# Row scatters spread over four attention steps with double-buffered rows, and the first expert tile's weights copied by VectorE

### What does this kernel compute?

```python
h = _layernorm(x) * (1 + ca) + sa
x = x + ga * attention(h)          # 16 heads of 8, causal, layer norm and Wo behind
h = _layernorm(x) * (1 + cb) + sb
bids = sigmoid(h @ conf_w.T + conf_b) * wealth
top_bids, chosen = top_k(bids, 2)
combine = sum(one_hot(chosen) * softmax(top_bids)[..., None], axis=2)
expert_out[e] = (silu(h @ gate_w[e].T) * (h @ up_w[e].T)) @ down_w[e].T
x = x + gb * sum_e(expert_out[e] * combine[..., e])
```

### Which lines change?

Each batch's eight scatters were gated to four units of exponentials in each of its steps 2 and 3 (two batches later). They are now gated to eight places in four steps in a row: three in step 3, two each in steps 0 and 1 of the next batch, one in its step 2. Since a batch's rows now stay in use for longer, rows and slots have two buffers, taken by batch parity, with one semaphore each. The last five scatters of batch 5 come after the last attention step, between the first expert tiles.

Four small tables of the routing move into a buffer that is free by then. In the last step the pad rows are set at its start instead of near its end. The Silu table is loaded before the last copy of attention values instead of behind it. The weights of the first expert tile are copied by VectorE at the end of its last attention step instead of by ScalarE ahead of its first tile; ScalarE's first copy is now that of tile 1.

```diff
--- before.py
+++ after.py
@@ -180,7 +180,7 @@
             sb(n, [P, TB]) for n in ("best1", "best2", "rank1", "rank2", "dbid", "edbid", "wsum", "wfirst"))
         slotf = sb("slotf", [P, 2, TB])
         pri = sb("pri", [P, NX])
-        rows = sb("rows", [P, TB, ROW])
+        rows = [sb(f"rows{i}", [P, TB, ROW]) for i in range(2)]
         xn2 = sb("xn2", [P, TB, E])
         h2T = sb("h2T", [P, S])
         st2 = sb("st2", [P, TB, 6])
@@ -197,7 +197,7 @@
         tok_i = sb("tok_i", [P, NT], I32)
         base_i = sb("base_i", [P, NX], I32)
         base = sb("base", [P, NX])
-        slots = sb("slots", [P, 2, TB], I32)
+        slots = [sb(f"slots{i}", [P, 2, TB], I32) for i in range(2)]
         slots_last = sb("slots_last", [P, 2, TB], I32)
         thr_i = sb("thr_i", [P, NT], I32)
         thr = sb("thr", [P, NT])
@@ -212,10 +212,6 @@
         full_base = sb("full_base", [P, NX])
         nfull = sb("nfull", [P, NX])
         nhead = sb("nhead", [P, NX + 1])
-        passed_by = sb("passed_by", [P, N2 * NX])
-        tile_used = sb("tile_used", [P, N2])
-        tile_row = sb("tile_row", [P, N2])
-        tile_e = sb("tile_e", [P, FTILES])
         tile_row_i = sb("tile_row_i", [P, FTILES], I32)
         tile_w_i = sb("tile_w_i", [P, FTILES], I32)
         dsc = [sb(f"dsc{i}", [P, 4]) for i in range(U)]
@@ -229,9 +225,9 @@
         taken_chain = sem("taken_chain")
         r_chain, ed_ready, slot_full, count_full = (
             sem("r_chain"), sem("ed_ready"), sem("slot_full"), sem("count_full"))
-        head_counted = sem("head_counted")
-        dispatch_ready, tiles_ready, dispatched, pads_out = (
-            sem("dispatch_ready"), sem("tiles_ready"), sem("dispatched"), sem("pads_out"))
+        head_counted, ew_first = sem("head_counted"), sem("ew_first")
+        dispatch_ready, tiles_ready, pads_out = sem("dispatch_ready"), sem("tiles_ready"), sem("pads_out")
+        dispatched = [sem(f"dispatched{i}") for i in range(2)]
         xg_in = [sem(f"xg_in{i}") for i in range(U)]
         xgT_full, xgT_ready, ew_ready, g_full, u_full, sg_ready, hh_ready = (
             sem("xgT_full"), sem("xgT_ready"), sem("ew_ready"), sem("g_full"), sem("u_full"), sem("sg_ready"),
@@ -283,6 +279,7 @@
         space_p = [probs[:, 1, :], 0]
         space_w = [probs[:, 0, :], 0]
         space_k = [kst_all[:].rearrange("p g j s -> p (g j s)").bitcast(F32), 0]
+        space_x = [xn[:].rearrange("p n e -> p (n e)"), 0]
         space_q = [qst_all[:].rearrange("p g j s -> p (g j s)").bitcast(F32), 0]
 
         def carve(space, *shape):
@@ -301,6 +298,7 @@
         sg, hh = ([carve(space_p, FF) for _ in range(2)] for _ in range(2))
         ew = [carve(space_w, 2, FF) for _ in range(2)]
         xgT = [carve(space_p, P) for _ in range(2)]
+        passed_by, tile_used, tile_row, tile_e = (carve(space_x, n) for n in (N2 * NX, N2, N2, FTILES))
         over_thr = passed_by[:, 0:NX * NT].rearrange("p (e i) -> p e i", e=NX)
         xg = [carve(space_k, ROW) for _ in range(U)]
         ysb = [carve(space_k, E) for _ in range(U)]
@@ -319,13 +317,18 @@
 
         def rows_of(b):
 
-            return rows_last if isinstance(b, int) and b == B - 1 else rows
+            return rows_last if b == B - 1 else rows[b % 2]
 
         yp = [probs[:, b // 4, b % 4 * 2 * TB * E:(b % 4 + 1) * 2 * TB * E].rearrange("p (k n e) -> p k n e", k=2, n=TB)
               for b in range(B)]
 
         def slots_of(b):
-            return slots_last if isinstance(b, int) and b == B - 1 else slots
+            return slots_last if b == B - 1 else slots[b % 2]
+
+        def dispatched_before(eng, b):
+
+            for i in range(2):
+                eng.wait_ge(dispatched[i], 16 * 2 * TB * len(range(i, b, 2)))
 
         passed = {e: sem(f"passed_{e}") for e in ("sp", "pe", "dve", "pool")}
 
@@ -352,6 +355,8 @@
         EARLY = 4
         FILL_LOAD, FILL_UNIT, FILL_MAX = 12, 4, 12
         LATER = {0: 4, 1: 5, 2: 6, 4: 7}
+        SCATTERS = ((3, 0), (3, 4), (3, 8), (0, 3), (0, 9), (1, 2), (1, 9), (2, 4))
+        IN_LAST = sum(g == G - 1 for g, _ in SCATTERS)
 
         def all_steps(step):
 
@@ -485,7 +490,7 @@
                 row = sp.value_load(padslots[0:1, e:e + 1], min_val=0, max_val=XROWS - P)
                 sp.dma_start(xd[bass.ds(row, P), :], padrows[:, e, :]).then_inc(pads_out, 16)
 
-            sp.wait_ge(dispatched, 16 * 2 * TB * FULL_B)
+            dispatched_before(sp, FULL_B)
             sp.wait_ge(t_full, UNITS * (STEPS - 2))
             sp.wait_ge(tiles_ready, 1)
             for j in range(N1):
@@ -495,7 +500,7 @@
                     pads_out_of(2 * (j - N1 + 7) + 1)
             sp.wait_ge(pads_out, 16 * (1 + NX))
             sp.wait_ge(tiles_ready, 2)
-            sp.wait_ge(dispatched, 16 * 2 * NT)
+            dispatched_before(sp, B)
             with sp.Fori(HEAD, TURNS - 1) as i:
                 for u in range(U):
                     tile_in(i, u)
@@ -954,7 +959,10 @@
             def gate_up(i, u):
                 j, par = U * i + u, u % 2
                 pe.wait_ge(xgT_ready, j + 1)
-                pe.wait_ge(ew_ready, j + 1)
+                if isinstance(i, int) and j == 0:
+                    pe.wait_ge(ew_first, 1)
+                else:
+                    pe.wait_ge(ew_ready, j)
                 if not (isinstance(i, int) and j < 2):
                     pe.wait_ge(hh_ready, j - 1)
                 for half, bank, full in ((0, psG, g_full), (1, psU, u_full)):
@@ -1252,6 +1260,7 @@
             high(1, q_full, qparts, q_hi)
             all_steps(step)
             h_norm(B - 2, (2, 3))
+            nc.scalar.preload_act_table(ACT.Silu)
             keep_values(B - 1, 3)
             L = B - 1
 
@@ -1299,11 +1308,9 @@
                         keep_weights(*at(i, u + 1))
                     silu(i, u)
 
-            nc.scalar.preload_act_table(ACT.Silu)
             act.wait_ge(ew_in, 16 * 12)
             act.wait_ge(tiles_ready, 1)
             act.wait_ge(pv_done, TB * (STEPS - 1))
-            keep_weights(0, 0)
             for j in range(N1):
                 if j == N1 - 1:
                     act.wait_ge(tiles_ready, 2)
@@ -1644,6 +1651,7 @@
                         maxima(*step_at(b, g, 2), 4)
                     if b == B - 1:
                         dve.wait_ge(head_counted, 1)
+                        dve.wait_ge(xT_full, B)
                         tiles_of(nfull)
                         running(nfull)
                     if there(b, g, 2):
@@ -1672,6 +1680,12 @@
                     if there(b, g, 2):
                         maxima(*step_at(b, g, 2), 10)
                 elif g == 3:
+                    if b == B - 1:
+                        dve.wait_ge(t_full, UNITS * (STEPS - 1))
+                        link(V.memset(padrows[:, :, 0:C_E0], 0.0))
+                        link(V.memset(padrows[:, :, C_E0], -1.0))
+                        link(V.memset(padrows[:, :, C_W0:], 0.0))
+                        V.tensor_copy(padrows[:, :, C_TOK], padtok[:]).then_inc(dispatch_ready, 1)
                     if there(b, g, 2):
                         maxima(*step_at(b, g, 2), 0)
                     if there(b, g, 1):
@@ -1695,17 +1709,21 @@
                         mean_var(st2, mv2, sr_chain, b - 1, rsr_ready)
                     if there(b, g, 2):
                         maxima(*step_at(b, g, 2), 6)
-                    if b == B - 1:
-                        dve.wait_ge(t_full, UNITS * (STEPS - 1))
-                        link(V.memset(padrows[:, :, 0:C_E0], 0.0))
-                        link(V.memset(padrows[:, :, C_E0], -1.0))
-                        link(V.memset(padrows[:, :, C_W0:], 0.0))
-                        V.tensor_copy(padrows[:, :, C_TOK], padtok[:]).then_inc(dispatch_ready, 1)
                     if there(b, g, 2):
                         maxima(*step_at(b, g, 2), 7)
                         maxima(*step_at(b, g, 2), 8)
                         maxima(*step_at(b, g, 2), 9)
                         maxima(*step_at(b, g, 2), 10)
+                    if b == B - 1:
+                        first_weights()
+
+            def first_weights():
+
+                dve.wait_ge(ew_in, 16 * 12)
+                dve.wait_ge(pv_done, TB * (STEPS - 1))
+                e = dve.value_load(tile_w_i[0:1, 0:1], min_val=0, max_val=NX - 1)
+                V.tensor_copy(ew[0].rearrange("p k f -> p (k f)"),
+                              gu_w[:, bass.ds(e, 1)].rearrange("p o k f -> p (o k f)")).then_inc(ew_first, 1)
 
             links = [0]
 
@@ -2027,8 +2045,8 @@
 
             def h_shift(b):
                 hold("pool", pool, h2_chain, b + 1)
-                if has_earlier(b) and rows_of(b) is rows:
-                    hold("pool", pool, dispatched, 16 * 2 * TB * b)
+                if 2 <= b < B - 1:
+                    pool.wait_ge(dispatched[b % 2], 16 * 2 * TB * (b // 2))
```

(73 more changed lines are left out.)

### Where does the old version spend its time?

How to read it: one execution, slowest core, us unless ns; L and a number is a source line. 1 busy time by engine, 2 the same in 40 slices (tenths; PEclk the granted TensorE clock), 3 DMA queues, 4 the chain that set the end, 5 groups by cost and what they waited for, 6 DMA issues and landing times.

```text
span 634.7 us, 16553 instructions
## 1 busy us (share of the span) xinstructions
PE 565.4 (89%) x5257; PEld 424.8 (67%) x5258; DVE 471.2 (74%) x1592; ACT 405.9 (64%) x716; POOL 244.1 (38%) x328
## 2 busy tenths in 40 slices
PE   5778999999898998998998987999888999999940
PEld 3455565666465565564564546999887999999930
DVE  5898787899797787796896863687765666667636
ACT  4425787878777786786786775686534655655612
POOL 5401301133723615416326243456554333343326
PEclk9597999999999898998998996999989999999975
DMA  4442668432333232322323011111321211111138
GB/s 125 132 121 70 176 173 224 130 110 74 95 93 93 82 93 72 103 77 71 106 82 93 3 36 27 40 44 53 103 78 53 53 50 50 42 50 50 40 124 289
DMA packets 61511, 56.82 MB, mean 90 GB/s; under 512 B 11156, under 2 KB 55572, under 8 KB 61444
## 3 DMA queue, kind: packets, MB, share of 16 engines
q1 hardware_dynamic: 56548, 44.88, 25.5%
q0 software_dynamic: 4320, 8.99, 4.3%
q10 hardware_dynamic: 576, 2.10, 0.8%
HBM read 36.92 MB, written 18.45 MB: 87 GB/s over the span
## 4 chain that ended last, share of the span: by engine, by line
PE 75%; DVE 6%; DMA 5%; issue 4%; ACT 3%; another core or an unknown queue 2%; SPq 2%; POOL 1%; ACTq 0%; POOLq 0%; DVEq 0%
PE psN L962 18%; PE psO L565 11%; PE psO L973 9%; PE psT L546 7%; PE psN L531 6%; PE psT L548 5%; PE psN L533 4%; PE psM L573 2%; ACT probs L1090 2%; DMA probs<-expert_out 2%; PE psM L591 2%; DVE negm L1408 1%; PE psM L614 1%; PE psM L596 1%
## 5 line engine op out<-in xcount | busy, mean ns | idle before, releaser
L1408 DVE TENSOR_REDUCE negm<-psN 128x1 f32<-128x512 f32 (+3 forms) x352 | 211.4, 634 | 49.6 <-PE psN L533 48.7
L1090 ACT ACTIVATE probs<-psT 128x512 f32<-128x512 f32 x320 | 179.6, 595 | 56.0 <-PE psT L548 41.0
L962 PE MATMUL psN<-probs 128*128 128x128 f32 x1136 | 142.2, 279 | 3.0 <-ACT probs L1283 2.3
L962 PEld LDWEIGHTS psN<-probs 128*128 128x128 f32 x1136 | 135.8, 196 | 3.6 <-issue 3.5
L546 PE MATMUL psT<-qst_all,kst_all 74*128 74x256 bf16 (+2 forms) x384 | 100.9, 281 | 13.4 <-ACT probs L1090 12.0
L2146 POOL DMA_INDIRECT expert_out<-kst_all,dest x71 | 69.2, 975 | 112.2 <-DVE kst_all L1914 107.6
L531 PE MATMUL psN<-kst_all,qst_all 74*128 74x256 bf16 (+2 forms) x384 | 102.2, 283 | 6.8 <-DVE negm L1408 4.1
L565 PE MATMUL psO<-probs,vaug 128*32 128x512 f32 (+3 forms) x1024 | 97.0, 458 | 0.1
L533 PE MATMUL psN<-kst_all,qst_all 117*128 117x128 bf16 x512 | 92.9, 225 | 0.0
L1283 ACT ACTIVATE probs<-gu_w 128x1024 f32 x71 | 74.9, 1056 | 25.4 <-PE psN L962 21.5
L1890 DVE TENSOR_TENSOR probs<-probs,psN 128x512 f32<-128x512 f32 x71 | 48.7, 686 | 53.0 <-PE psN L962 27.9
(11 more groups left out here) (241 smaller groups left out, 743.2 us busy)
## 6 DMA issues: line engine op xcount, KB each, us to landing
qst_all<-q_parts_dram SPq DMA_DIRECT2D x96, 96.0 KB
kst_all<-k_parts_dram SPq DMA_DIRECT2D x96, 96.0 KB
kst_all<-dispatched SPq DMA_DIRECT2D x71, 66.0 KB
q_parts_dram<-qparts SPq DMA_DIRECT2D x24, 128.0 KB, 2.4
k_parts_dram<-kparts SPq DMA_DIRECT2D x24, 128.0 KB, 1.8
xall<-in_x SPq DMA_DIRECT2D x8, 256.0 KB, 3.4
gu_w<-in_gateT SPq DMA_DIRECT2D x4, 512.0 KB, 5.1
gu_w<-in_upT SPq DMA_DIRECT2D x4, 512.0 KB, 4.9
```

What stands on the lines that cost most here:

```text
L962: mm = pe.matmul(bank[par][:, c * P:(c + 1) * P], ew[par][:, half, c * P:(c + 1) * P], xgT[par], start=True, stop=True)
L1090: nc.scalar.activation(probs[:, g % 2, 512 * u:512 * (u + 1)], psT[:, u % TBANKS, :], ACT.Exp, scale=SOFTMAX_SCALE).then_inc(exp_done, 1)
L1408: nc.vector.tensor_reduce(dst, src, axis=AX.X, op=ALU.max, negate=True).then_inc(nat_done, 1)
```

### How fast was the old version?

| | |
|---|---|
| time, median of 3 runs | 632.87 us (631.29 to 634.27) |
| profiled execution: time, span | 636.49 us, 634.7 us |
| TensorE busy, matmuls | 565.4 us, 89% of the span |
| VectorE, ScalarE, GpSimd busy | 74%, 64%, 38% |
| mean granted TensorE clock | 0.945 of full speed |
| last stretch of attention, first expert tile | 381 to 392 us of the span |

### What happened to the run time?

The edit saved 3.4% of the run time.

The kernel after takes 611.18 us (median of five runs, 610.79 to 612.94) against 632.87 us before: a ratio of 0.9662, 95% interval 0.9637 to 0.9687.

A forecast was written before the change was run, and what follows sets the result against it. TensorE was taken as the limit over the attention steps, with the hand-over to the experts setting the end. 632.87 less 2.34 (idle gap) less 0.9 (clock), scatters at zero, gave 629.6 us, range 626.3 to 633.6.

The forecast's parts named there:

- The spreading of the scatters: Attention steps: scatters only move, from eight places over two steps to eight over four; GpSimd far from full; priced at zero.
- A faster kernel: Whole kernel: faster by over 0.5%, chance 0.47; within 0.5%, chance 0.38; predicted 629.6 us.
- The second buffer: Attention, GpSimd: takes away the one wait of a GpSimd operation for a scatter, 2.5 us; no gain counted.
- The hand-over: Attention to experts: TensorE goes on right after the transposes, saving 2.34 us idle, plus 0.9 us of clock.
- The table load: Hand-over, ScalarE: the Silu table, 1.28 us, is loaded while ScalarE still waits for TensorE.
- the clock was counted as half regained: First gate and up products: 1.9 us lost to the clock, half counted back, 0.9 us, as it was 0.68 before the gap.
- The slower case: Scatters ahead of other GpSimd work delay next batch's loads or routing about 1 us in six batches, about 636 us; slower 0.15.

### Why was the prediction wrong?

The main cause of the 21.7 us: in the kernel before, GpSimd sent up to four scatters straight after one another, one every 1.27 us, because the slots that they needed were ready only at the end of step 2 (the third of a batch's four attention steps, numbered from 0). Each row of four in step 3 of batches 3 to 7 held up ScalarE's exponentials for 2.3 to 2.7 us, 12.2 us in five waits, and after these waits the granted clock of TensorE fell: it averaged 0.87 to 0.89 in four of the five steps, and 1.00 in the kernel after. The five steps together took 69.6 us before and 48.7 us after. Batch 2, whose row was as close, lost only 1.5 us (12.31 against 10.79). Putting four scatters of each batch of the kernel after back into a row in step 3, and nothing else, made the kernel 632.5 us, 0.4% under the kernel before (0.0 to 0.8%); with three in a row it took 620.2 us.

- **The spreading of the scatters was priced at zero.** This step failed: by the run with four put back (632.5 us against 611.2, or 0.996 of the kernel before against 0.966) it is worth 19 to 21 us. It rested on three readings: no wait of TensorE named a scatter, only one GpSimd operation waited for one, and GpSimd had slack. All three were true and none bears on the question, since the harm of a scatter did not run through a semaphore of its own. The list of TensorE's waits held the harm, as 12.0 us in 12 waits for exponentials, 9.3 of them right behind the five waits above. Had one asked in turn what the exponentials waited for, these five would have stood there with no known releaser, each some 6 us behind the start of a row of four scatters. The same could be read from the steps: step 3 took 10.65 us in batch 1, which scatters nothing, and 16.08 us in batch 3.
- **A faster kernel was forecast, but for the smaller cause.** It was to come from the hand-over from attention to experts, which gave 2 to 4 us; nearly all of the 21.7 us came from the part that was to give nothing. Nor were all 64 scatters moved, as was said, but the 48 of batches 0 to 5.
- **The second buffer.** It was to take away GpSimd's one wait of 2.5 us for a scatter, and after, no such wait shows. Its main use is another: it lets a batch's rows live on into the next batch, without which eight scatters cannot be spread over four steps.
- **The hand-over, forecast at 3.2 us (2.34 us of TensorE's idle time and 0.9 us of clock), is of the right size.** With the old hand-over and the new scatters the kernel took 615.4 us against 611.2; by the ratios to the kernel before, 0.969 and 0.966, it is about 2 us, within the noise of both. Two details were off. The table load was to be hidden and was not: ScalarE sat 2.90 us on a shift from GpSimd ahead of it, and the first Silu came 7.3 us after the last exponential's end instead of 9.8. And the clock was counted as half regained, as it stood at 0.68 just before the gap; the first products ran wholly at full clock, 2.02 us instead of 3.75. With the scatters spread and the old hand-over kept, the clock stood at 1.00 over the 5.2 us behind the last exponential, so the 0.68 too seems to have come with the row of scatters.
- **The slower case**, scatters in new places ahead of other GpSimd work that would delay the next batch, did not appear: steps 0 to 2 took 234.5 us before and 234.1 us after.

Why a row of scatters stops the pipeline is narrowed down, not settled. In the first of the five waits VectorE and ScalarE, waiting for different results of TensorE, both went on at 204.0 us. The matmuls' records end at 201.13 and 201.35, but their semaphores were raised only at 203.99 and 204.03, where those for such scores usually follow the record by 0.01 to 0.02 us. VectorE's own semaphores in the same stretch came 0.01 us after its operations. So the late thing is TensorE's completion, by its own work or by its report. The Trainium skill, "Perfetto Trace Analysis", section "Tensor Engine Instruction (MATMUL, LD_WEIGHTS)", says that a matmul's recorded end is estimated and that its semaphore goes up only once PSUM has acknowledged the writes. The 2.7 and 2.9 us between these records and their semaphores agree with that.

It does not go with the bytes of the rows: with three scatters of 32-byte rows added right in front of one in step 2 the kernel took 628.2 us, with full rows of 528 bytes 629.8 us. Nor does it need the loads around it: with the last four scatters of a batch in a row in step 2, where few loads move, the kernel took 625.8 us, with waits of 3.2 to 3.7 us in four of five batches, and a step with a DMA share of 0.54 but no scatter ran at full speed. What is left is the number of scatters, of their 128 row writes or of GpSimd's turns at issuing them, in a short time. Which part of the chip gets full was not tried. Every timed run here lists a granted clock, so all seem to have run with the profiler on; whether a row of scatters holds up TensorE as long without it was not tried either.

### What carries over to other kernels?

Spread indirect scatters in time: here 2.5 us from start to start cost nothing that was seen (TensorE had no gap and a clock of 1.00 in step 3 of batches 3 to 6), while 1.27 us cost 6 to 9 us over six rows of three and 19 to 21 us over six rows of four, on engines that never wait for the scatter itself. When a wait is put down to another engine, ask what that engine waited for, and compare equal steps with and without the suspect before you price a move at zero. A gate on one semaphore doesn't space anything if a later one is what releases the whole group.

### What was not expected of the hardware?

- Four indirect DMAs in a row from GpSimd, of 128 rows and 0.97 us each by their records, held up ScalarE, which waited for TensorE, by 2.3 to 3.7 us at a time in most rows; the longest wait was shorter in some (1.2 us in batch 2 of the kernel before, 1.6 and 1.9 us in two batches with four put back in a row). Three held it up by 1.4 to 1.9 us in five of six rows. Between 32 and 528 bytes a row in three of the four no difference was seen.
- The stall outlasts the last scatter's record, which ends at 202.97 while ScalarE goes on at 204.06. The Trainium skill, "Perfetto Trace Analysis", section "DMA Instruction — SWDGE (GPSIMD)", says that such a record ends when the descriptors are made and not when the data has moved. This trace agrees: packets of GpSimd's queue still start after 202.97, and the last ends at 204.36.
- A gap of that size can be paid twice, since the granted clock may fall after it: with four in a row put back in step 3 it averaged 0.78 in that step of batch 3. With four in a row in step 2 that step kept 1.00, but in three of four batches the step 3 behind it had a clock of 0.75 to 0.86 and took 1.3 to 2.8 us longer than in the kernel after.
- The experts' part has such waits still, after as before, where routing scatters and result scatters follow one another: 8.0 us in three waits without a known releaser from 381 to 500 us before. What spreading them would give was not tried. Such waits of ScalarE after, from 358 to 480 us:

```profile
ACT probs L1300 <- remote: 8.5, 3, 3.2
...
ACT probs L1292 <- remote: 3.2, 3, 1.8
```
